# Moving the bias of the second expert from a TensorE matmul to a ScalarE copy, in the expert stage of a fused kernel

**Trace summary.** The page is one execution under the profiler, slowest core; times in us unless marked ns, Lnnn a source line. Parts: engine busy times, 40 slices in busy tenths (PEclk is TensorE's granted clock), DMA queues, the critical chain, the costliest instruction groups (busy, mean ns, idle before and its releaser), DMA issues. The chain is left out here.

```text
span 759.4 us, 14150 instructions
## 1 busy us (share of the span) xinstructions
PE 657.6 (87%) x3705; PEld 514.2 (68%) x3705; DVE 626.5 (82%) x1408; ACT 476.7 (63%) x1167; POOL 533.9 (70%) x623
## 2 busy tenths in 40 slices
PE   3666899999999798989697888449999999999995
PEld 1433677677777565767475776328888888888884
DVE  5389999999999999989999647648777777777774
ACT  3556678989999686978684576614444444444442
POOL 4467657988888767899868863767656565555656
PEclk9999899999999999999999898659999999999999
DMA  4998889899999767889788488864553443434420
GB/s 116 250 138 134 100 129 134 114 154 151 139 150 148 110 106 107 160 152 153 149 151 153 119 231 169 213 189 118 85 85 58 76 73 64 79 67 71 79 49 2
DMA packets 104899, 93.50 MB, mean 123 GB/s; under 512 B 16252, under 2 KB 84439, under 8 KB 104695
## 3 DMA queue, kind: packets, MB, share of 16 engines
q1 hardware_dynamic: 87446, 77.62, 57.3%
q0 software_dynamic: 16176, 12.75, 9.7%
q10 hardware_dynamic: 1200, 2.23, 0.9%
HBM read 34.03 MB, written 25.61 MB: 79 GB/s over the span
## 5 line engine op out<-in xcount | busy, mean ns | idle before, releaser
L1876 POOL DMA_INDIRECT out<-res,index x91 | 141.3, 1553 | 90.2 <-DVE res L1946 72.2
L781 POOL TENSOR_TENSOR rs_prod<-rT,state_rows 128x512 f32<-128x512 f32 x128 | 138.8, 1092 | 46.8 <-DVE state_rows L1407 45.3
L1402 DVE TENSOR_TENSOR kv<-key,v_spread 128x512 f32<-128x512 f32 x128 | 84.3, 669 | 7.9 <-DMA v_spread<-vT 6.3
L1849 ACT ACTIVATE sig<-ps_a 128x256 f32<-128x256 f32 x91 | 35.0, 385 | 82.2 <-PE ps_a L1780 69.0
L1407 DVE TENSOR_TENSOR_SCAN state_rows<-decay,state_rows,kv 128x512 f32<-128x512 f32 x64 | 79.9, 1269 | 0.2
L1407 DVE TENSOR_TENSOR_SCAN state_rows<-decay,kv 128x512 f32<-128x512 f32 x64 | 76.0, 1207 | 0.2
L1913 DVE SCALAR_TENSOR_TENSOR half<-ps_b,xg,sig 128x256 f32<-128x256 f32 x91 | 44.0, 483 | 32.7 <-ACT sig L1851 32.7
L1185 PEld LDWEIGHTS ps_k<-w,gel 128*128 128x128 f32 x512 | 59.8, 196 | 13.2 <-issue 11.0
L1851 ACT ACTIVATE sig<-ps_b 128x256 f32<-128x256 f32 x91 | 35.0, 384 | 50.6 <-PE ps_b L1780 50.6
L1185 PE MATMUL ps_k<-w,gel 128*128 128x128 f32 x512 | 62.7, 282 | 1.2 <-ACT gel L1023 1.2
L1906 DVE SCALAR_TENSOR_TENSOR ps_a<-ps_a,xg,sig 128x256 f32<-128x256 f32 x91 | 44.3, 487 | 22.3 <-ACT sig L1849 22.3
(11 more groups left out here) (320 smaller groups left out, 2011.7 us busy)
## 6 DMA issues: line engine op xcount, KB each, us to landing
v_spread<-vT SPq DMA_DIRECT2D x128, 256.0 KB, 5.4
xg<-sorted_scratch SPq DMA_DIRECT2D x91, 130.0 KB, 2.2
xin<-in_L_attn_x SPq DMA_DIRECT2D x16, 256.0 KB, 6.4
x<-in_L_attn_x SPq DMA_DIRECT2D x16, 256.0 KB, 5.5
out<-x SPq DMA_DIRECT2D x16, 256.0 KB, 6.4
sorted_scratch<-gel SPq DMA_DIRECT2D x4, 910.0 KB, 8.5
tokens_scratch<-h SPq DMA_DIRECT2D x12, 256.0 KB, 5.9
stage<-tokens_scratch SPq DMA_DIRECT2D x16, 128.0 KB, 4.9
```

The source lines that it names most:

```text
L781: pool.tensor_tensor(rs_prod[:, p, idx % 4], rT[p][:], state[idx][:, p * NT:(p + 1) * NT], ALU.mult).then_inc(s["rs_ready"], 1)
L1402: dve.tensor_tensor(kv[idx % 2][:], key[:], v_spread[idx % SPREADS][:], ALU.mult).then_inc(s["kv_ready"], 1)
L1876: pool.indirect_dma_start(out_rows, bass.IndirectOffsetOnAxis(ap=index[k % RESULTS][:, i:i + 1], axis=0), res[k % RESULTS][:, i, :], None, ...
```

**Starting point.**

| what | value |
|---|---|
| time, median of 3 runs | 774.23 us (771.28 to 774.37) |
| span of the profiled execution | 759.4 us |
| TensorE busy in it | 657.6 us (87%) |
| VectorE busy | 626.5 us (82%) |
| GpSimd busy | 533.9 us (70%) |
| ScalarE busy | 476.7 us (63%) |
| first and last bias matmul of the expert stage | 506.2 us, 747.2 us |

**Computes.**

```python
gate_scores = jax.nn.softmax(jnp.einsum('btd,ed->bte', x, Wg), axis=-1)
topk_val, topk_idx = jax.lax.top_k(gate_scores, 2)
topk_val = topk_val / (topk_val.sum(axis=-1, keepdims=True) + EPS)
comb = (jax.nn.one_hot(topk_idx, E, dtype=x.dtype) * topk_val[..., None]).sum(axis=-2)
for e in range(E):
    h = jnp.einsum('btd,hd->bth', x, W1[e]) + b1[e]
    a, b = jnp.split(h, 2, axis=-1)
    g = a * jax.nn.sigmoid(b)
    eo = jnp.einsum('bth,dh->btd', g, Wo) + bo
    out = out + eo * comb[..., e:e + 1]
x = x + gb * out
```

**Change tried.** From group 10 on, the first matmul into `ps_b` (the bias) is left out on TensorE. In its place ScalarE copies the bias row of the high expert, from a new table `bias_rows` that holds all 8 x 512 biases on all 128 partitions, into the bank, and the three remaining matmuls add to it. The table is filled by eight broadcast DMAs, issued by ScalarE behind its first sigmoid. ScalarE now reads the number of the high expert from `pair_table` into a register of its own. The copy for group j waits until VectorE has read group j-2's `ps_b` (`glu_b`), and TensorE waits for the copy (`seeded`). The bias of the low expert stays a matmul.

```diff
@@ -1694,6 +1694,7 @@
     GROUPS = early_groups + late_groups
     PAIRS, EARLY_PAIRS = (GROUPS + 1) // 2, early_groups // 2
     LOADS, RESULTS, TABLE_AT = 6, 4, 2
+    FIRST_SEED = 10
     LAST_BATCHES = early * NQ - RG
 
     with ExitStack() as ctx:
@@ -1704,6 +1705,7 @@
             return ctx.enter_context(nc.psum_tensor(name, [P, 512], F32))
 
         out_b = sb("out_b", [P, P])
+        bias_rows = sb("bias_rows", [P, E * H2])
         parts_f, parts = sb("parts_f", [P, P]), sb("parts", [P, P], F32R)
         xg = sb("xg", [P, 2 * LOADS, ROW])
         xT_hi, xT_lo = ([sb(f"{n}{i}", [P, 2 * P], F32R) for i in range(2)] for n in ("xT_hi", "xT_lo"))
@@ -1720,7 +1722,7 @@
 
         s = Signals(nc, "experts", (
             "small_in parts_set xT_ps xT_hi_ready xT_lo_ready a_ps b_ps sig_a_ready sig_b_ready half_ready glu_a glu_b glu_ready "
-            "gT_ps gT_ready y_ps biased res_ready lo_set listed table_step tables_set left_set").split(),
+            "gT_ps gT_ready y_ps biased res_ready lo_set listed table_step tables_set left_set bias_in seeded").split(),
             {"x_in": LOADS, "stored": RESULTS})
 
         def members(k):
@@ -1773,11 +1775,13 @@
 
             def expert(dst, first, k, i, done_):
                 cols_of = slice(i * P, (i + 1) * P)
-                w_first, w_rest, bias = (w[:, bass.ds(first, H2)] for w in (w_hi[:].rearrange("p e h -> p (e h)"), w_lo[:].rearrange("p e h -> p (e h)"), bias_all))
-                pe.matmul(dst[:], parts[:], bias, start=True, stop=False)
-                pe.matmul(dst[:], xT_hi[k % 2][:, cols_of], w_first, start=False, stop=False)
-                pe.matmul(dst[:], xT_hi[k % 2][:, cols_of], w_rest, start=False, stop=False)
-                pe.matmul(dst[:], xT_lo[k % 2][:, cols_of], w_first, start=False, stop=True).then_inc(done_, 1)
+                w_first, w_rest = (w[:, bass.ds(first, H2)] for w in (w_hi[:].rearrange("p e h -> p (e h)"), w_lo[:].rearrange("p e h -> p (e h)")))
+                pe.matmul(dst[:], xT_hi[k % 2][:, cols_of], w_first, start=False, stop=False, skip_group_check=True)
+                pe.matmul(dst[:], xT_hi[k % 2][:, cols_of], w_rest, start=False, stop=False, skip_group_check=True)
+                pe.matmul(dst[:], xT_lo[k % 2][:, cols_of], w_first, start=False, stop=True, skip_group_check=True).then_inc(done_, 1)
+
+            def bias(dst, first):
+                pe.matmul(dst[:], parts[:], bias_all[:, bass.ds(first, H2)], start=True, stop=False, skip_group_check=True)
 
             def group(k, i):
                 j = 2 * k + i
@@ -1790,7 +1794,12 @@
                     pe.wait_ge(s["xT_lo_ready"], k + 1)
                 if j >= 2:
                     pe.wait_ge(s["glu_ready"], j - 1)
+                bias(ps_a[j % 2], low)
                 expert(ps_a[j % 2], low, k, i, s["a_ps"])
+                if j < FIRST_SEED:
+                    bias(ps_b[j % 2], high)
+                else:
+                    pe.wait_ge(s["seeded"], j - FIRST_SEED + 1)
                 expert(ps_b[j % 2], high, k, i, s["b_ps"])
 
             def turn_glu(k):
@@ -1842,13 +1851,37 @@
                     act.wait_ge(s["b_ps"], 2 * (k - 1))
                 act.activation(xT_hi[k % 2][:, 0:n * P], ps_t[k % 2][:, 0:n * P], ACT.Copy).then_inc(s["xT_hi_ready"], 1)
 
-            def gates(j):
+            def low_gate(j):
                 act.wait_ge(s["a_ps"], j + 1)
                 if j >= 2:
                     act.wait_ge(s["glu_ready"], j - 1)
                 act.activation(sig[j % 2][:, 0], ps_a[j % 2][:, HE:H2], ACT.Sigmoid).then_inc(s["sig_a_ready"], 1)
+
+            def high_gate(j):
                 act.wait_ge(s["b_ps"], j + 1)
                 act.activation(sig[j % 2][:, 1], ps_b[j % 2][:, HE:H2], ACT.Sigmoid).then_inc(s["sig_b_ready"], 1)
+
+            def load_bias():
+
+                for e in range(E):
+                    act.dma_start(bias_rows[:, e * H2:(e + 1) * H2], ins["L0_ffn_b1"][e:e + 1, :].broadcast_to([P, H2])).then_inc(s["bias_in"], 16)
+
+            def high_expert(j):
+
+                if not FIRST_SEED <= j < GROUPS:
+                    return None
+                if j == early_groups:
+                    act.wait_ge(s["tables_set"], 1)
+                both = act.value_load(pair_table[0:1, j:j + 1], min_val=0, max_val=(E - 1) * H2 * (PACK + 1))
+                return (both >> 12).with_bounds(min_val=0, max_val=(E - 1) * H2)
+
+            def seed(j, high):
+
+                if FIRST_SEED <= j < GROUPS:
+                    if j == FIRST_SEED:
+                        act.wait_ge(s["bias_in"], 16 * E)
+                    act.wait_ge(s["glu_b"], j - 1)
+                    act.activation(ps_b[j % 2][:], bias_rows[:, bass.ds(high, H2)], ACT.Copy).then_inc(s["seeded"], 1)
 
             def keep_glu(k):
                 n = members(k)
@@ -1859,13 +1892,21 @@
 
             round_pair(0)
             for k in range(PAIRS):
-                gates(2 * k)
+                high = high_expert(2 * k + 1)
+                low_gate(2 * k)
+                if k == 0:
+                    load_bias()
+                seed(2 * k + 1, high)
+                high_gate(2 * k)
                 if k + 1 < PAIRS:
                     round_pair(k + 1)
                 if k >= 1:
                     keep_glu(k - 1)
+                high = high_expert(2 * k + 2)
                 if members(k) == 2:
-                    gates(2 * k + 1)
+                    low_gate(2 * k + 1)
+                    high_gate(2 * k + 1)
+                seed(2 * k + 2, high)
             keep_glu(PAIRS - 1)
 
         @block.gpsimd
```

**Outcome.** New time over old: 0.9743, so faster.

The changed kernel takes 755.02 us (median of 4 runs, 754.08 to 756.75) against 774.3 us (771.28 to 776.37): ratio 0.9743, 95% interval 0.9709 to 0.9778. That is 19.3 us less, inside the predicted range of 753 to 763 us.

The account below looks back on a forecast made before the run. TensorE, full in the expert stage, was taken as the bound: 774.2 - 18.6 (81 bias matmuls x 0.23 us) + about 1 us of early delay and lost slack gives about 756.5 us, range 753 to 763 us.

Parts of the forecast that it names:

- The pacer and the price: Expert stage: TensorE is the bound; dropping the bias matmul in 81 groups at 0.23 us each saves 18.6 us.
- early delay and lost slack: Loss added to the forecast time after the saved matmuls: about 1 us.
- some 0.6 us: Room between the even group's copy ending on ScalarE near 604.5 and TensorE wanting ps_b at 605.17, less the load.
- The odd group's copy: On ScalarE: delays the second gate, rounding and transposed eviction by about 0.3 us, which double buffers should take up.
- The sum for ScalarE: Per pair: about 2.1 us of copies and register loads on some 2.5 us, 4.6 us, near the limit.
- the strongest way to the other side: Register loads and waits make ScalarE the pacer at 5.4 us a pair, about 780 us; chance of slower 0.05.
- The two register loads: ScalarE, each pair: two loads of the table entry, priced by TensorE's at about 0.30 us with 0.15 us behind.
- The table load: Eight broadcast loads, 256 KB each, once under the first ten groups: at most about 1 us of ScalarE's issuing.

**Why the prediction of the time was right, and where its sum for ScalarE was not.**

The main cause is that TensorE paces the expert stage, busy for all of every stretch behind its first groups, and that a bias matmul of 512 columns held it for 0.23 us in each of 81 groups. With that matmul dropped and nothing in its place the kernel took 756.0 us (ratio to before 0.9748); with the whole change, copies and all, 755.0 us (0.9743); before, 774.3 us.

- The pacer and the price. The forecast took 0.23 us, the distance of two starts, and not the row's own 0.39 us, which is a latency. Pairs went from 5.26 to 4.79 us, and from group 10 to group 90 the changed kernel took 191.77 us where a second trace of the kernel before took 210.47 us: 18.7 us for the 80 matmuls that lie between these two starts, 0.234 us each. The forecast was 81 x 0.23 = 18.6 us, and it added about 1 us for early delay and lost slack, of which nothing shows: 774.3 - 755.0 = 19.3 us, and the interval of the ratio allows 17.2 to 22.5 us. The latencies would have given 81 x 0.39 = 31.6 us. The Trainium skill, "TensorE: Matmul & The Clock Gate", section "Back-to-back issue gap", puts the sustained spacing in a stream of weight loads and matmuls at about 131 ns for 512 columns, and the gap of an isolated matmul at columns / 2.4 + 2.5 ns, 216 ns for 512. The stream of this trace does not agree with the first: its 0.23 us is near the second and slightly above, and the measurement decides.

- The copies are off the path. The forecast saw some 0.6 us between the end of the even group's copy and the moment at which TensorE wants the bank, less a register load of about 0.45 us. The trace after shows 0.73 us (602.04 to 602.77 us), and the load takes nothing off it. With each copy made twice the second one ends 0.63 us later, TensorE starts 0.08 us late, pairs go to 4.98 us and the kernel takes 763.6 us. So the room was real: one copy fits, a second does not. The odd group's copy was to delay the sigmoid of the even group's `ps_b` by about 0.3 us; that sigmoid starts at 603.77 us, 0.14 us behind the end of the matmul that it reads, where before the change it was 0.03 us (601.02 to 601.05 us).

- The sum for ScalarE was mis-sized. The forecast had 2.5 us of old work and 2.1 us of new, 4.6 us in a period of 4.8 us, "near the limit", and from it came the strongest way to the other side, about 780 us. Measured, ScalarE idled 1.59 us of the 4.79 us, so it is held for 3.2 us. Two steps failed. The two register loads (0.28 us and 0.15 us each on ScalarE's sequencer, 0.9 us in a pair) were counted as if they stood in line with its activations: with each made twice the kernel took 757.2 us and pairs stayed at 4.79 us. And the copies were added at their full duration to the busy time of the old work, though an activation that is ready starts before the one ahead has ended: the sigmoid behind a copy of 0.60 us starts 0.52 us behind the copy's start (603.25 to 603.77 us). Five of the eight activations of a pair are overlapped so, by 0.08 to 0.11 us each, 0.5 us in all, and 4.6 - 0.9 - 0.5 = 3.2 us. The Trainium skill, "ScalarE: Activation LUTs", section "What ACT_TABLE_LOAD costs", puts the overlap of back-to-back activations at about 93 ns, and the trace agrees with its 80 to 110 ns. Even with both copies doubled ScalarE idled 0.62 us in a pair of 4.98 us: it was not its total that set the pace but the one copy that TensorE waits for.

- The table load. The forecast allowed it at most about 1 us of ScalarE's issuing. The eight issues took 4.7 us (507.3 to 512.0 us), so that size was wrong, but the time shows nothing of it beyond the noise: with the load alone added to the kernel before, 776.7 us against 775.2 us, ratio 1.0013 (0.9992 to 1.0034), and with the load spread over four pairs 757.1 us. ScalarE stands idle in that stretch in any case, 5.2 and 9.4 us at a time, in the kernel before too. Every traced execution with the load has this idle time, so what the load would cost without it is not shown.

- What the forecast could not know: the trace of before that it read, 15 us shorter than the times, is not a typical execution, and the 15 us lie in the first ten groups. These groups took 28.5 us; in a second trace of the same kernel they took 43.2 us, and its span was 772.0 us, not 759.4 us; no timed run of that kernel took less than 771.28 us. The forecast took its 18.6 us off the measured time and not off the span, and so was not touched. Whoever compares the two first traces alone sees a gain of 5.4 us and a table load that seems to cost 14 us. Both are wrong.

**What to carry to other kernels.**

Where one engine is full, work moved off it is worth the distance of its starts, not the duration of its rows, as long as each piece put elsewhere ends before the full engine asks for it. Here that one deadline decided, which the copy of 0.60 us met with 0.73 us to spare, and not the other engine's total. Where the span of a profile and the times of the runs are far apart, take a second trace before reading a stall into the change. A sum that begins with a copy of another engine also needs TensorE to add to what that engine wrote: the Trainium skill, "PSUM — Partial Sum Buffer", section "The four PSUM rules", says that ScalarE's writes leave the status bits that decide between adding and overwriting as they are, so a seed counts only where an earlier matmul has left them set, and that only a seed of 0 is safe in either case. No timing here shows those bits. The biases are not 0, so the kernel relies on the bits being set: its copies begin only at group 10, when both `ps_b` banks have been written by five groups each.

**What the runs showed of the hardware that was not expected.**

The first groups of the stage stall in most of the traced executions. In the second trace of the kernel before, ScalarE idles 5.2 us and then 9.4 us ahead of two of its sigmoids, and the profile names a remote releaser. TensorE had ended the matmuls that these two read 4.7 us and 13.6 us before they start (at 511.34 and 512.27 us, against 516.04 and 525.86 us), so ScalarE was not waiting for them. In seven of the eight traces, those of the changed kernel and of every variant among them, groups 0 to 10 took 41.7 to 43.8 us; in the first trace of before they took 28.5 us. The stall is the same with a DMA share of 0.94 and of 0.42, and with the table load at any moment. TensorE's clock is lower in it. From 520 to 530 us the first and the second trace of before show (columns: window, its length, busy time of PE, PEld, DVE, ACT, POOL, clock, DMA share, GB/s):

```profile
520.00:530.00 10.00, 9.89 (x59) 8.30 (x57) 8.56 (x29) 4.43 (x11) 7.87 (x8) 1.00 0.30 87
```

```profile
520.00:530.00 10.00, 2.92 (x9) 1.91 (x8) 2.03 (x6) 2.09 (x6) 3.85 (x5) 0.50 0.30 94
```

In the second the granted clock was 0.50, the 1.2 GHz level, while TensorE was busy 2.92 us of the 10 us. What causes the holes was not tried and stays open; by the two traces of before, 43.2 - 28.5 us, an estimated 14 us are to be had there, nearly as much as this change brought.

Register loads on ScalarE's sequencer cost the stream of activations nothing that can be measured: with four of about 0.45 us in a pair in place of two, the pair stayed at 4.79 us.
